# The last two batches' expert slots by one-hot matmuls instead of scatters and a table reload

## The chip, the core and the metric

One core of a Trainium2 chip runs one program. The metric is the device time of one execution in microseconds (us). TensorE, VectorE, ScalarE, GpSimd and SyncE run side by side and meet by semaphores; SyncE and GpSimd issue DMAs.

## What is computed

A decoder layer on x (4 batches x 512 tokens x 512 channels). The first two parts are a linear attention with decay over chunks of 128 tokens and a selective scan (state 16); both end in a layer norm. The third, which the change concerns, sends each token to 8 of 64 experts that take 256 tokens each:

```python
logits = x @ router_weight.T
probs = jax.nn.softmax(logits, axis=-1)
topw, topi = jax.lax.top_k(probs, K)
topw = topw / jnp.sum(topw, axis=-1, keepdims=True)
flat_e = topi.reshape(-1)
oh = jax.nn.one_hot(flat_e, E, dtype=jnp.int32)
pos = jnp.take_along_axis(jnp.cumsum(oh, axis=0), flat_e[:, None], axis=1)[:, 0] - 1
xe = jnp.zeros((E, C, H), x.dtype).at[flat_e, pos].set(x_rep, mode='drop')
gu = jnp.einsum('ech,ehf->ecf', xe, gate_up_proj)
g, u = jnp.split(gu, 2, axis=-1)
h = jax.nn.silu(g) * u
ye = jnp.einsum('eci,eih->ech', h, down_proj)
y_flat = jnp.where(valid[:, None], ye[flat_e, jnp.minimum(pos, C - 1)], 0.0)
y = jnp.sum(y_flat.reshape(-1, K, H) * topw.reshape(-1, K)[..., None], axis=1)
```

A slot is the pair of expert and place, expert x 256 + pos; the kernel needs for each of the 16384 slots the number of the token that sits in it.

## The kernel before

The program is two blocks. `mixers` does attention, scan and routing batch by batch; `experts` then loops over 64 experts, gathers each expert's 256 token rows with indirect DMAs by the list `tokens` (128 partitions x 64 experts x 2), multiplies, and adds the result to the output rows with indirect DMAs. A block change waits until every engine has finished and drained (L143 in the profile).

In `mixers` each batch b has four chunks c of 128 tokens, and each chunk has eight units k of the scan, numbered n through all batches. The order of the work on every engine is written out by hand, in the same loop over b and c, with work of the attention and of the batch before put between the units. Per unit: GpSimd makes the scan's input (`inputs`, L1035), ScalarE its decays (`decays`, L799), VectorE scans (`scan`, L1226) and multiplies by the output coefficients (L1232), TensorE sums over the states (`sum_states`, L396). GpSimd may be two units ahead of VectorE's scan: `inputs(n)` waits for the first half of `scan(n - 2)` and for the sum of unit n - 3. The last sum of a chunk is taken from PSUM by `take_y` (L1240) at the first unit of the next chunk, and the last one at the end.

Routing of batch b - 1 runs inside chunks 0 and 1 of batch b: logits, `shift_logits`, `choose` (the eight best), `count_places` (places by matmuls), `find_slots` (the 8 slot numbers + 1 of each token, largest first) and `tell_slots` (slots as integers for the scatter). GpSimd's `scatter` (L1140) then writes token numbers into `slot_table` in DRAM, 32 indirect DMAs a batch, one per unit from chunk 2 on and through the first two chunks of the next batch. In batch 3 (the last) it sends the rest of batch 1 in chunks 0 and 1 and 14 of batch 2 in chunks 2 and 3; three more come ahead of the row roots of the tail and 15 behind them.

The last batch's own routing is the tail of `mixers`: sums, norms and logits, `choose`, `count_places`, and `split_slots` (L1374 to L1399): slot numbers are split into a high and a low part of 16 values, one-hots of both are made by VectorE (L1390, eight operations in four pieces), ScalarE multiplies the low ones by the token number (L1021), TensorE multiplies them (L558), and VectorE picks the blocks that belong together. SyncE stores the result (L763, `last_slots`). In `experts` SyncE loads `slot_table` and `last_slots`, VectorE merges them (L1838 to L1844), TensorE transposes the table (L1704), and a cast (L1847) makes `tokens`, for which GpSimd's first gather (L1634) waits. A slot without a token points to a spare row.

## Time and profile before

| | us |
|---|---|
| median of 3 runs | 1346.63 (1346.26 to 1353.73) |
| profiled execution | 1349.46 |
| its span, first to last instruction | 1347.6 |
| busy: TensorE, VectorE, ScalarE, GpSimd | 1138.9, 1100.1, 853.8, 1003.9 |

The profile is of one execution; its times count from the span's start. A line of a time line is start, duration, engine, line of the kernel, operation, what it writes from what, shape and count; in brackets stands how long the engine was idle before it and who ended that. PE is TensorE, DVE VectorE, ACT ScalarE, POOL GpSimd, SP SyncE; a q behind an engine's name is its queue's instruction rather than the engine's work. Batch 3's chunk 2 begins near 683.2 us, its chunk 3 near 720.6; the tail begins near 757.3; `experts` begins at 801.04.

### The profile page before, as it was taken

What the parts mean: (1) busy time and instruction counts of PE and PEld (TensorE: products, weight loads), DVE (VectorE), ACT (ScalarE), POOL (GpSimd) and SP (SyncE); (2) the same over time, 40 slices, a digit from 0 to 9 for tenths busy, and PEclk for the clock granted to TensorE, in tenths of its full rate; (3) what the DMA queues carried; (4) which work ended last, traced back from release to release, by engine and by line L of the source; (5) the groups of instructions that cost most, each with busy time, mean ns of one, the idle gap of its engine ahead of it and who ended that gap; (6) DMA issues with size and microseconds to landing.
All of it is one profiled execution on the core that took longest, in us unless ns stands there. A gap on an engine that the chain in (4) does not pass through costs nothing. (4 is left out here: it accounts for less than half of the span.)

```text
span 1347.6 us, 19321 instructions
## 1 busy us (share of the span) xinstructions
PE 1138.9 (85%) x6389; PEld 757.4 (56%) x6389; DVE 1100.1 (82%) x1536; ACT 853.8 (63%) x1536; POOL 1003.9 (74%) x796
## 2 busy tenths in 40 slices
PE   7489997898979779967887718999999999999950
PEld 2234443354424434433443418999999999999940
DVE  2379988989968799878798566998888989898846
ACT  5474585734756444847345326888878888888843
POOL 0778768777899997999988744777777777777644
PEclk9698887997889789878978658999999999999985
DMA  6525425323242432163133306999999999999978
GB/s 244 140 72 191 110 65 145 99 70 83 49 111 61 124 84 51 46 154 106 38 83 102 98 13 208 302 315 305 308 304 306 305 313 301 313 301 311 285 138 326
DMA packets 97490, 235.26 MB, mean 175 GB/s; under 512 B 20704, under 2 KB 21216, under 8 KB 96752
## 3 DMA queue, kind: packets, MB, share of 16 engines
q1 hardware_dynamic: 65648, 162.66, 39.5%
q0 software_dynamic: 31744, 71.37, 22.3%
q8 instruction: 52, 0.85, 0.3%
q14 instruction: 46, 0.38, 0.1%
HBM read 147.48 MB, written 52.94 MB: 149 GB/s over the span
## 5 line engine op out<-in xcount | busy, mean ns | idle before, releaser
L1226 DVE TENSOR_TENSOR_SCAN hst<-hst,dbu 128x512 f32<-128x512 f32 x256 | 299.2, 1214 | 97.1 <-POOL dbu L1035 71.8
L1035 POOL TENSOR_TENSOR dbu<-rep,bc 128x1024 f32<-128x1024 f32 x128 | 301.8, 2360 | 64.1 <-PE y_ps L396 35.3
L1642 POOL DMA_INDIRECT sum_rows<-ye,tokens x128 | 205.5, 1606 | 98.4 <-ACT ye L1721 75.6
L396 PE MATMUL y_ps<-dbu,cs 128*32 128x512 f32 x512 | 167.8, 741 | 70.3 <-DVE dbu L1232 62.6
L799 ACT ACTIVATE hst<-rep,small_sb 128x512 f32<-128x512 f32 x256 | 165.9, 685 | 56.8 <-DVE dbu L1232 51.5
L1634 POOL DMA_INDIRECT xe<-x_rows,tokens x128 | 150.6, 1176 | 61.4 <-issue 37.8
L434 PE MATMUL ring<-first_raw,xT 128*128 128x512 f32 x384 | 176.7, 604 | 0.5 <-DVE x2T L1314 0.5
L1232 DVE TENSOR_TENSOR dbu<-hst,bc 128x1024 f32<-128x1024 f32 x128 | 156.7, 1224 | 4.4
L1684 PE MATMUL low<-xh,w1h 128*128 128x256 f32 x512 | 150.5, 294 | 0.0
L1684 PE MATMUL low<-xh,w1l 128*128 128x256 f32 x512 | 145.3, 284 | 0.0
L1684 PE MATMUL low<-xl,w1h 128*128 128x256 f32 x512 | 145.2, 284 | 0.0
L1797 DVE TENSOR_TENSOR w1l<-first_raw,w1h 128x1024 fp32r<-128x1024 f32 (+1 forms) x128 | 117.0, 955 | 9.2 <-ACT w1h L1739 0.4
L434 PEld LDWEIGHTS ring<-first_raw,xT 128*128 128x128 f32 x384 | 69.3, 190 | 96.4 <-issue 96.4
L1140 POOL DMA_INDIRECT slot_table<-tok_i,idx_s x96 | 100.0, 1041 | 18.9 <-issue 18.1
L1790 DVE TENSOR_TENSOR xl<-turn,xh 128x512 fp32r<-128x512 f32 x128 | 82.7, 686 | 34.2 <-ACT xh L1731 33.4
L1739 ACT ACTIVATE w1h<-first_raw 128x1024 fp32r<-128x1024 f32 (+1 forms) x128 | 101.0, 844 | 8.0 <-PEq L143 8.0
L1684 PEld LDWEIGHTS low<-xl,w1h 128*128 128x128 f32 x512 | 98.6, 193 | 0.0
L396 PEld LDWEIGHTS y_ps<-dbu,cs 128*32 128x32 f32 x512 | 20.7, 118 | 138.6 <-DVE dbu L1232 78.7
L1684 PEld LDWEIGHTS low<-xh,w1h 128*128 128x128 f32 x512 | 98.5, 192 | 0.1
L1684 PEld LDWEIGHTS low<-xh,w1l 128*128 128x128 f32 x512 | 98.4, 192 | 0.0
L455 PEld LDWEIGHTS ring<-qT,kT 32*128 32x128 f32 x512 | 52.3, 296 | 70.1 <-ACT qT L774 36.3
L455 PE MATMUL ring<-qT,kT 32*128 32x128 f32 x512 | 60.9, 407 | 26.2 <-ACT kT L774 26.2
(198 smaller groups left out, 2680.0 us busy)
## 6 DMA issues: line engine op xcount, KB each, us to landing
first_raw<-in_gate_up SPq DMA_DIRECT2D x64, 768.0 KB, 9.8
rep<-made SPq DMA_DIRECT2D x256, 128.0 KB
second_raw<-in_down SPq DMA_DIRECT2D x64, 256.0 KB, 5.1
bc<-bc_rows SPq DMA_DIRECT2D x64, 128.0 KB, 3.2
second_raw<-in_down SPq DMA_DIRECT2D x64, 128.0 KB, 7.2
rows<-sum_rows SPq DMA_DIRECT2D x16, 512.0 KB, 8.9
sum_rows<-x2T SPq DMA_DIRECT2D x1, 4608.0 KB, 17.2
xT<-in_x_turned SPq DMA_DIRECT2D x16, 256.0 KB, 3.0
```

The costliest lines, as they stand in the source:

```text
L396: ins = pe.matmul(y_ps[rows, :], sel, dbu[:, n % WORK, g, :], start=(k == 0), stop=(k == QUADS - 1))
L434: ins = pe.matmul(ps[:, :], xT[:, t % 2, k, :], wqkv[:, "qkv".index(name), k, :], start=(k == 0), stop=(k == KD - 1))
L455: ins = pe.matmul(ps[:, g * P:(g + 1) * P], kT[r * HD:(r + 1) * HD, g, :], qT[r * HD:(r + 1) * HD, g, :], start=True, stop=True)
L799: act.activation(hst[:, at % HBANKS, :], rep[:, i % 2, g, 0, :], ACT.Exp, scale=a_sc[:, 4 * m + 2 * half + g, k:k + 1]).then_inc(da_ready, 1)
L1035: pool.tensor_tensor(dbu[:, n % WORK, :, :], rep[:, i % 2, :, 1, :], bc[:, k, 0, :].unsqueeze(1).broadcast_to([P, 2, T]), ALU.mult).then_i ...
L1226: dve.tensor_tensor_scan(h, h, dbu[:, n % WORK, i, :], 0.0, ALU.mult, ALU.add).then_inc(scanned, 1)
L1232: dve.tensor_tensor(dbu[:, n % WORK, :, :], hst[:, first:first + 2, :], bc[:, k, 1, :].unsqueeze(1).broadcast_to([P, 2, T]), ALU.mult).the ...
L1634: pool.indirect_dma_start(xe[:, e % RAW, j, :], None, x2_dram, bass.IndirectOffsetOnAxis(ap=tokens[:, e, j:j + 1], axis=0))\
L1642: pool.indirect_dma_start(sum_dram[e % SUMS], bass.IndirectOffsetOnAxis(ap=tokens[:, e, j:j + 1], axis=0), ye[:, e % YE, j, :], None, comp ...
L1684: ins = pe.matmul(dst, w[:, s, k, at:at + P], x[:, s, k, :], start=(k == 0 and n == 0), stop=(k == KD - 1 and n == 2))
L1739: act.activation(w1h[:, e % 2, :, cols], w1[:, e % RAW, :, cols], ACT.Copy).then_inc(w1h_ready, 1)
L1797: dve.tensor_tensor(w1l[:, e % 2, :, cols], w1[:, e % RAW, :, cols], w1h[:, e % 2, :, cols].bitcast(F32), ALU.subtract).then_inc(w1l_ready, 1)
```

## The change

Slots of batches 0 and 1 are still scattered to `slot_table`. Those of batches 2 and 3 don't go through DRAM any more. A slot number splits into a row of 128 (place mod 128) and a column of 128 (expert x 2 + place / 128), which is the layout of `tokens`. For 128 tokens and each of the 8 choices VectorE makes a one-hot of the column and one of the row, ScalarE multiplies the row's by the token number + 1, and eight accumulating 128x128 matmuls put the numbers where `tokens` wants them.

- Batch 2: `number_slots` at the end of chunk 1 of batch 3 in the place of `tell_slots`; for its four tiles of 128 tokens one-hots behind units 1 and 4 of chunk 2 and 0 and 3 of chunk 3 (`HOT_AT`); ScalarE scales two units later, TensorE multiplies three units later, VectorE adds the result to the list four units later (`add_slots`). These one-hots compare with `count16`, read with a step of zero over the 8 choices.
- The table of batches 0 and 1 is loaded by SyncE in chunk 2 of batch 3, made float by VectorE, transposed by TensorE and added like the others.
- Batch 3: `find_slots`, `number_slots` and `place_last` in the tail. Its one-hots compare with `count8`, the counts laid out eight times each. Empty slots get spare rows by two operations, and `tokens` is ready in SBUF when the block ends.
- `experts` begins with the gathers. GpSimd scatters nothing in chunks 2 and 3 of batch 3 or in the tail.
- Of the constants, `lane` is no longer loaded, and the table is cleared to zero.

```diff
+HOT_AT = ((2, 1), (2, 4), (3, 0), (3, 3))
+HOTS = {SLOT_COUNT * (B - 1) + UNIT * c + k: j for j, (c, k) in enumerate(HOT_AT)}
+
+
+def hots_due(n, later=0):
+
+    return (HOTS[n - later],) if n - later in HOTS else ()
 
...
+        hot = acc[:, :, :].rearrange("p m t -> p (m t)").bitcast(F16).rearrange("p (i h s k) -> p i h s k", i=2, h=2, k=TOPK)
+        hot_last = (bc[:, :, :, :].rearrange("p q a t -> p (q a t)").bitcast(F16)
+                    .rearrange("p (j h s k) -> p j h s k", j=NT, h=2, k=TOPK))
+        count8 = xT[:, 0, :, :].rearrange("p k n -> p (k n)").bitcast(F16).rearrange("p (s k) -> p s k", k=TOPK)
+        tokens_f = tokens[:, :, :].bitcast(F32)
+        tab_i, tab_f = u_sb[:, 2, 0:P].bitcast(I32), u_sb[:, 2, P:2 * P]
...
-            def place_tokens(i):
-                ps = to_fill(pe, f"slots{i}")
...
+            def place_tokens(j):
+                pe.wait_ge(lows_numbered, j + 1)
+                ps = to_fill(pe, f"slots{j}")
+                for k in range(TOPK):
+                    ins = pe.matmul(ps[:, 0:P], hot[:, j % 2, 1, :, k], hot[:, j % 2, 0, :, k],
+                                    start=(k == 0), stop=(k == TOPK - 1))
+                ins.then_inc(fill_sem(f"slots{j}"), 1)
+
+            def turn_table():
+                pe.wait_ge(table_float, 1)
+                ps = to_fill(pe, "table")
+                pe.transpose(ps[:, 0:P], tab_f, ident).then_inc(fill_sem("table"), 1)
+
+            def place_last():
+                ps = to_fill(pe, "slots_last")
+                for j in range(NT):
+                    pe.wait_ge(lows_numbered, NT + j + 1)
+                    for k in range(TOPK):
+                        ins = pe.matmul(ps[:, 0:P], hot_last[:, j, 1, :, k], hot_last[:, j, 0, :, k],
+                                        start=(j == 0 and k == 0), stop=(j == NT - 1 and k == TOPK - 1))
+                ins.then_inc(fill_sem("slots_last"), 1)
...
                     sum_states(n + 4)
+                    for j in hots_due(n + 4, 3):
+                        place_tokens(j)
                     if back and c == 1:
                         count_places(b - 1)
...
                     sum_states(n + 6)
+                    for j in hots_due(n + 6, 3):
+                        place_tokens(j)
+                    if last and c == 2:
+                        turn_table()
...
-            for i in range(2):
-                place_tokens(i)
+            place_last()
...
+                        if c == 2 and k == 1 and last:
+                            sp.wait_ge(scattered, 16 * NT * TOPK * (B - 2))
+                            sp.dma_start(tab_i, table_dram[0:SLOTS, 0].rearrange("(n p) -> n p", p=P)).then_inc(table_loaded, 16)
...
-            sp.wait_ge(slots_ready, 2)
-            sp.dma_start(last_dram.rearrange("(g p l) -> p g l", p=P, l=ROW), slots_of[:, :, :]).then_inc(slots_stored, 16)
-            sp.wait_ge(slots_stored, 16)
...
+            def number_lows(at, lows):
+                act.wait_ge(hots_made, at + 1)
+                col = C_TOK + NT * (B - 2) + at
+                act.activation(lows, lows, ACT.Copy, scale=cs[:, col:col + 1]).then_inc(lows_numbered, 1)
...
                     decays(n + 3)
+                    for j in hots_due(n + 3, 2):
+                        number_lows(j, hot[:, j % 2, 1, :, :])
...
+            for j in range(NT):
+                number_lows(NT + j, hot_last[:, j, 1, :, :])
...
-                        if b and c >= 2 and UNIT * c + k >= 2 * UNIT + 2:
+                        if b and not last and c >= 2 and UNIT * c + k >= 2 * UNIT + 2:
...
-            scatter(B - 2, sent, sent + 3)
             for j in range(NT):
                 row_root(j)
-            scatter(B - 2, sent + 3, NT * TOPK)
-            pool.wait_ge(scattered, 16 * NT * TOPK * (B - 1))
+            pool.wait_ge(scattered, 16 * NT * TOPK * (B - 2))
...
-            def split_slots():
...
+            def number_slots(b, own):
+                own.settle()
+                own.step(dve.tensor_scalar(slot_i[:, 0, :, :], idxf[:, 0, :, :], float(P - 1), None, ALU.add))
+                own.settle()
+                own.step(dve.tensor_scalar(slot_i[:, 1, :, :], slot_i[:, 0, :, :], 7, None, ALU.arith_shift_right))
+                own.step(dve.tensor_scalar(slot_i[:, 2, :, :], slot_i[:, 0, :, :], P - 1, None, ALU.bitwise_and))
+                own.settle()
+                own.step(dve.tensor_scalar(place_of[:, 0, :, :], slot_i[:, 1, :, :], -1.0, None, ALU.add))
+                dve.tensor_copy(place_of[:, 1, :, :], slot_i[:, 2, :, :]).then_inc(placed, 1)
+                assert own.n == PLACE_STEPS, own.n
+
+            def make_hots(j, hots, count):
+                for h in range(2):
+                    ins = dve.tensor_tensor(hots[:, h, :, :], place_of[:, h, j, :].unsqueeze(1).broadcast_to([P, P, TOPK]),
+                                            count, ALU.is_equal)
+                ins.then_inc(hots_made, 1)
+
+            def number_tokens(j):
+                dve.wait_ge(placed, 1)
+                if j >= 2:
+                    full(dve, f"slots{j - 2}")
+                make_hots(j, hot[:, j % 2], count16[:, :].unsqueeze(2).broadcast_to([P, P, TOPK]))
+
+            def add_slots(use, done):
+                ps = full(dve, use)
+                if done:
+                    taken(dve, done)
+                dve.tensor_tensor(tokens_f, ps[:, 0:P].rearrange("p (e j) -> p e j", j=CJ), tokens_f, ALU.add)\
+                    .then_inc(drain_sem(use), 1)
+
+            def place_last(own):
+                own.settle()
+                dve.wait_ge(placed, 2)
+                for j in range(NT):
+                    make_hots(j, hot_last[:, j], count8)
+                taken(dve, f"slots{NT - 1}")
+                ps = full(dve, "slots_last")
+                spares = key[:, 0:2, :].rearrange("p j e -> p (j e)").rearrange("p (e j) -> p e j", j=CJ)
+                own.step(dve.tensor_tensor(tokens_f, ps[:, 0:P].rearrange("p (e j) -> p e j", j=CJ), tokens_f, ALU.add))
+                own.settle()
+                own.step(dve.scalar_tensor_tensor(out=spares, in0=tokens_f, scalar=0.0,
+                                                  in1=cs[:, C_SPARE:C_SPARE + CJ].unsqueeze(1).broadcast_to([P, EXPERTS, CJ]),
+                                                  op0=ALU.is_equal, op1=ALU.mult))
+                own.settle()
+                dve.scalar_tensor_tensor(out=tokens[:, :, :], in0=tokens_f, scalar=-1.0, in1=spares,
+                                         op0=ALU.add, op1=ALU.add).then_inc(tokens_ready, 1)
+
...
                     scan(n + 3)
+                    for j in hots_due(n + 3):
+                        number_tokens(j)
+                    for j in hots_due(n + 3, 4):
+                        add_slots(f"slots{j}", f"slots{j - 1}" if j > 1 else "table" if j else None)
+                    if last and c == 2:
+                        dve.wait_ge(table_loaded, 16)
+                        dve.tensor_copy(tab_f, tab_i).then_inc(table_float, 1)
...
                     scan(n + 7)
-                    if back and c == 1:
+                    for j in hots_due(n + 7):
+                        number_tokens(j)
+                    for j in hots_due(n + 7, 4):
+                        add_slots(f"slots{j}", f"slots{j - 1}" if j > 1 else "table" if j else None)
+                    if last and c == 2:
+                        add_slots("table", "slots0")
+                    if back and c == 1 and not last:
                         tell_slots(b - 1, chain["route"])
-                    if t == 0:
-                        dve.wait_ge(lane_loaded, 16)
-                        dve.tensor_copy(clear, lane).then_inc(zeroed, 1)
+                    if c == 1 and last:
+                        number_slots(b - 1, chain["route"])
...
+            dve.tensor_copy(count8, cs[:, C_COUNT:C_COUNT + P].unsqueeze(2).broadcast_to([P, P, TOPK]))
             chain["route"] = shift_logits(B - 1)
             choose(B - 1, chain["route"])
-            assert chain["route"].n == LAST_STEPS, chain["route"].n
-            split_slots()
+            find_slots(B - 1, chain["route"])
+            number_slots(B - 1, chain["route"])
+            place_last(chain["route"])
...
-            dve.wait_ge(table_loaded, 16)
...
-            dve.tensor_copy(tokens[:, :, :].rearrange("p e j -> p (e j)"), turn_ps[0][:, 0:P]).then_inc(tokens_ready, 1)
...
```

## Rows read from the trace of the kernel before

**Rows 1.** Stretches: start:end, length, busy (x instructions) of PE, PEld, DVE, ACT, POOL, clock, DMA.

```profile
683.20:720.60 37.40, 35.08 (x160) 16.38 (x156) 33.94 (x36) 17.95 (x29) 32.78 (x26) 0.81 0.30 71
...
683.20:757.30 74.10, 60.97 (x284) 27.06 (x280) 66.69 (x68) 34.88 (x53) 63.67 (x52) 0.78 0.34 91
```

**Rows 2.** Time line of chunks 2 and 3, VectorE's waits.

```profile
709.95 2.35 DVE L1226 TENSOR_TENSOR_SCAN hst<-hst,dbu 128x512 f32<-128x512 f32 x2 [1.24 <-ACT hst L799]
...
717.00 2.35 DVE L1226 TENSOR_TENSOR_SCAN hst<-hst,dbu 128x512 f32<-128x512 f32 x2 [1.85 <-POOL dbu L1035]
...
738.63 2.35 DVE L1226 TENSOR_TENSOR_SCAN hst<-hst,dbu 128x512 f32<-128x512 f32 x2 [0.87 <-POOL dbu L1035]
...
757.29 0.75 DVE L1240 SCALAR_TENSOR_TENSOR y<-u_sb,small_sb,y_ps 128x512 f32<-128x512 f32 x1 [2.03 <-PE y_ps L396]
```

**Rows 3.** Time line from the counted places to the first gather.

```profile
781.38 0.42 DVE L1374 SCALAR_TENSOR_TENSOR x2T<-ring,chose 128x256 f32<-128x256 f32 x1 [0.48 <-PE ring L546]
...
801.04 1.57 ACT L1739 ACTIVATE w1h<-first_raw 128x1024 fp32r<-128x1024 f32 x2 [8.03 <-PEq L143]
...
805.45 1.74 POOL L1634 DMA_INDIRECT xe<-x_rows,tokens  x1 [15.62 <-DVE tokens L1847]
```

**Rows 4.** Line 143, the block change: duration ns min/median/max, first and last start us.

```profile
L143 POOLq DRAIN  x1: 7911/7911/7911, 792.9 to 792.9; - x1
...
L143 SPq COMPARE_BRANCH  x1: 38/38/38, 798.1 to 798.1; - x1
```

**Rows 5.** Time line, scatter issues of batches 1 and 2.

```profile
679.10 0.96 POOL L1140 DMA_INDIRECT slot_table<-tok_i,idx_s  x1 [0.30 <-issue]
...
738.76 1.01 POOL L1140 DMA_INDIRECT slot_table<-tok_i,idx_s  x1 [0.17 <-issue]
```

**Rows 6.** Time line of the tail, ahead of the first row's root.

```profile
762.11 0.18 DVE L1481 BATCH_NORM_AGGREGATE mv<-st 128x2 f32<-128x6 f32 x1
762.17 0.95 POOL L1140 DMA_INDIRECT slot_table<-tok_i,idx_s  x1 [0.30 <-issue]
```

**Rows 7.** Groups of VectorE's instructions, 776 to 806 us: count, busy us, mean ns, idle.

```profile
L1390 DVE TENSOR_TENSOR bc<-x2T,cs 128x1024 f16<-128x1024 int32 x8 | 9.2, 1218 | 0.0
```

**Rows 8.** Time line in chunk 1, and line 1336: duration ns min/median/max, first and last start.

```profile
661.30 2.35 POOL L1035 TENSOR_TENSOR dbu<-rep,bc 128x1024 f32<-128x1024 f32 x1
...
661.63 2.31 DVE L1323 TENSOR_TENSOR x2T<-x2T,small 128x256 f32<-128x256 f32 x1
...
L1336 DVE TENSOR_TENSOR x2T<-x2T,small x4: 424/850/1281, 292.8 to 780.5; 128x256 f32<-128x256 f32 x4
```

**Rows 9.** Time line, GpSimd's other work in chunk 2.

```profile
692.25 1.26 POOL L1057 TENSOR_TENSOR y<-y,x 128x512 f32<-128x512 f32 x1
...
709.39 2.48 POOL L1107 TENSOR_TENSOR rot<-qk,cs 128x512 f32<-128x512 f32 x2 [1.92 <-ACT qk L774]
```

**Rows 10.** A group of ScalarE's in `experts`, and two lines of the time line.

```profile
L1739 ACT ACTIVATE w1h<-first_raw 128x1024 fp32r<-128x1024 f32 x13 | 13.8, 1060 | 8.0 <-PEq L143 8.0
...
786.34 1.01 PE L558 MATMUL ring<-bc 128*128 128x128 f16 x8 [4.99 <-ACT bc L1021]
...
804.88 0.29 DVE L1847 CAST tokens<-turn 128x128 int32<-128x128 f32 x1 [0.57 <-PE turn L1704]
```

**Rows 11.** Time line, `find_slots` and `tell_slots` of batch 2.

```profile
676.47 0.43 DVE L1342 SCALAR_TENSOR_TENSOR x2T<-ring,chose 128x256 f32<-128x256 f32 x1
...
678.65 0.60 DVE L1354 MAX8 idxf<-x2T 128x8 f32<-128x64 f32 x4
...
683.08 0.18 DVE L1364 SCALAR_TENSOR_TENSOR idx_s<-idxf 128x32 int32<-128x32 f32 x1
```

**Rows 12.** The tail: VectorE's wait for the logits, and two groups.

```profile
775.94 0.42 DVE L1312 TENSOR_REDUCE small<-ring 128x4 f32<-128x256 f32 x1 [9.05 <-PE ring L528]
...
L1379 DVE TENSOR_TENSOR x2T<-x2T 128x256 f32<-128x256 f32 x1 | 0.4, 412 | 0.0
...
L1382 DVE TENSOR_SCALAR x2T<-x2T 128x256 int32<-128x256 int32 x1 | 0.3, 293 | 0.1
```

189 lines of the change are left out of this document (79 added, 110 removed).

## The prediction

> **What bounds the kernel now.** I read the table of stretches first [rows 1]: the reader is to see that in the last two chunks of the fourth batch (683.20 to 757.30 us) VectorE and GpSimd are both near full (66.69 and 63.67 us of 74.1) and ScalarE half empty, so that VectorE work added there lengthens the stretch unless it falls into a wait. The time line of that stretch shows how little wait there is: VectorE stands still 1.24 us for ScalarE, 1.85 and 0.87 us for GpSimd [rows 2], 3.96 us together. At the end of the mixers stand 2.03 us for TensorE [rows 2]; they belong to the last sum and don't shrink. Then I read the tail as a chain. The places of the last batch are counted at 781.38 us, the first gather of the experts is issued at 805.45 [rows 3]: 24.07 us of pure latency, everything behind it waits. In it are one-hot parts of 128x1024, a store, a reload and a block change, whose rows show who comes last: SyncE is through at 798.1 us, but GpSimd's drain, which begins behind its last scatters at 792.9, lasts 7.911 us, to 800.8 [rows 4]; the first instruction of the next block starts at 801.04 [rows 3]. So the third batch's scatters in the tail set the block's end, by 2.7 us.
>
> **Removed.** (a) In the stretch, 14 scatter issues of GpSimd, each 1.01 us with 0.17 us ahead of it [rows 5]: 14 x 1.18 = 16.5 us. This gives back only what VectorE waited for GpSimd: 1.85 + 0.87 us. (b) 18 scatter issues in the tail. Three stand ahead of the first row's root: its statistics are there at 762.29 us, and an issue holds GpSimd from 762.17 to 763.12 [rows 6]. The root, the norm and the turns of the rows follow from it, so I count 0.65 us gained (0 to 0.83). (c) The old split, store, reloads and table merge: all inside the 24.07 us. ScalarE's wait on routed and the copy of the lane constants lie far from any late engine: nothing.
>
> **Added in the stretch.** Four times (units 1 and 4 of chunk 2, 0 and 3 of chunk 3) VectorE makes two one-hots of 128x1024. The nearest row is the old split, the same operation and size: 1.218 us, 9.2 us for eight, so 2.4 us a pair [rows 7]. But both inputs lie in SBUF, and this trace shows what that costs beside GpSimd: a VectorE product of 128x256 that is asked for at 661.63, inside a GpSimd product from 661.30 to 663.65, takes 2.31 us and ends 0.29 us behind that; one of the same size and kind takes 0.424 us alone and up to 1.281 behind a shorter GpSimd product [rows 8]. So a pair costs 2.4 us plus the rest of the running GpSimd product, plus a whole one if a second is ready and gets in between. GpSimd's product for unit n+2 waits for the first scan of unit n, so right behind a scan the next is mostly not ready; its other work decides. Pair one meets the gate of 1.26 us that GpSimd begins at 692.25 [rows 9], just as VectorE is through with unit 1: 3.7 us. Pair two finds GpSimd waiting for ScalarE's keys, 1.92 us [rows 9]: 2.4. Pair three meets some 0.5 us of a product that now comes later, and the decayed queries, which have the gate's shape: 4.2. Pair four: without scatters GpSimd has nothing to do until the next scan: 2.4. Sum 12.7 us; bounds 9.6 (no meeting) and 28.5 (two whole 2.35 us products at each pair, 4 x 7.1).
>
> Five adds into the token list are 128x128 from PSUM, by the old cast 0.29 us each [rows 10]; the one for slots3 stands ahead of the last take, inside the 2.03 us, so 4 x 0.29 = 1.2. The table's copy to float has the same shape: 0.3. number_slots has five small operations for the three it replaces, at 0.18 us each [rows 11]: +0.4. ScalarE's four scalings are 1.06 us each (128x1024) [rows 10]; it is idle more than half of the stretch, and behind them on its queue stand decays that wait for a later scan, so nothing; without that cover 4.2 us. TensorE's 32 products of 128 columns are 8 in 1.01 us [rows 10], 4.0 us; it gets as much air from the later scans, so nothing, but in chunk 2 it is busy 35.08 of 37.4 us [rows 1], and up to 2 us could show. Both operands of these products are read in steps of eight, those of the old ones were dense; no row shows what that costs, and at twice the time each the tail would be 1.0 us longer. SyncE's new wait on the scatters of the first two batches holds up the next turned input and the step copies behind it, but the last of those is issued at 679.10 us [rows 5], 4 us before chunk 2 begins; the table's load then has three units of scans until VectorE asks for it. Nothing.
>
> The stretch: 12.7 + 1.2 + 0.3 + 0.4 - 3.96 = **+10.6 us**.
>
> **The new tail, from the same event.** find_slots takes 2.78 us (676.47 to 679.25), number_slots about 1.0 [rows 11]; eight one-hots 9.2 [rows 7], with GpSimd now idle; the last scaling 1.06, its eight products 1.01, three operations of 128x128 3 x 0.29 [rows 10], handovers about 0.4. The block then ends on VectorE, since GpSimd's drain begins near 768 us and is over long before: 0.25 us from the old drain's end to the next block's first instruction, and 0.28 us from the cast's end (805.17) to the first gather [rows 3, 4, 10]. Sum 16.9 us against 24.07: **-7.2 us**, and -0.65 us from the roots. SyncE's stores and GpSimd's wait are over by then. The copy that makes count8, 1.2 us, stands where VectorE waits 9.05 us for the logits [rows 12]: nothing.
>
> For the eight one-hots of the tail there is a lower bound: VectorE takes 0.293 us for 256 elements in one form and 0.412 in another [rows 12], so some forms stream two elements at a time; 0.12 us per 256 is 0.48 us each, 3.9 us over eight. I take the upper end, since the row nearest to them is the same operation.
>
> Sum: 10.6 - 7.2 - 0.65 = +2.8 us. The profiled execution took 1349.46 us (span 1347.6, 1.9 us around it) and would take 1352.2; it lies 2.8 us above the median of the runs, so the forecast of the median is 1346.63 + 2.8 = 1349.4 us.
>
> **Rivals.** 1. *Faster one-hots in the tail*, by the bound above: only there is the constant laid out element by element in 16 bits, like the one-hots; the four pairs in the stretch read a repeated one. 1349.4 - 3.9 = 1345.5 us. For it: the two durations at one size; against it: no form with two inputs shows it in this trace. The Trainium skill ("VectorE: DVE Perf Modes", The perf-mode tier table) gives tensor_tensor this second speed when all operands are 16-bit in SBUF; no run here has shown it.
>
> 2. *Hidden work*: GpSimd, not VectorE, sets the stretch's pace, and the 16.5 us it loses cover all that VectorE gains. Then the stretch adds nothing, and the tail alone counts: 1346.63 - 7.85 = 1338.8 us. For it: the two waits for GpSimd; against it: they are 2.7 us of 74.
>
> 3. *Slower, by the shared way to SBUF*: each pair meets a GpSimd product at its start and another between its halves, 28.5 instead of 12.7 us, so 1349.4 + 15.8 = 1365.2 us. It decides when three of the four pairs pay it (some 11 us more, 1360). For it: the wait at 661.63; against it: GpSimd's own wait for the scan.
>
> **Chances.** Forecast 0.42, rival 1 0.32, rival 2 0.16, rival 3 0.10. A measurement of this kernel tells a change from none at about 1%: below 1333.2 or above 1360.1 us. The forecast and rivals 1 and 2 lie inside (0.90); rival 2 with the faster one-hots comes to 1334.9, close to the edge, from which I take 0.02 for faster; of rival 3 about 0.02 falls short of 1360, which leaves 0.08 for slower. So faster 0.02, same 0.90, slower 0.08. The range goes from 1338 (rival 2) to 1358 (the forecast with half of rival 3's price) and leaves out about 2 in 10.
>
> **What would show it.** The pairs in the stretch as VectorE operations of 128x1024 that last well over 1.22 us where a GpSimd product overlaps them; the last take_y some 10 us later, VectorE's waits for GpSimd gone; at the block change GpSimd's drain over early and the next block's first instruction within 0.3 us of VectorE's last; 16.9 us (13 by rival 1) from the first operation of find_slots to the first gather; from there to the end the same 542.1 us as before (1347.6 - 805.45). The forecast is wrong if that last distance changes, if GpSimd's drain still comes last, if TensorE's projections of chunk 2 slow down because the scans before them come later, or if the pairs cost one of the bounds.

## The result: 1354.6 us, within 1% of before, and the profile after

The changed kernel took 1354.63 us (median of 5 runs, 1353.24 to 1355.95) beside 1349.17 us of the kernel before (5 runs, 1346.26 to 1353.73): ratio 1.0044, 95% interval 1.0024 to 1.0064. Run once more, on another occasion, it gave 1351.42 beside 1349.45 us: 1.0018, 1.0000 to 1.0035. The first interval leaves 1 out, the second only just reaches it; by the bound of 1% both are no change, and both lie inside the range of 1338 to 1358. The profiled execution took 1355.95 us (span 1354.1).

To see where time went, both traces are cut at the same events. Times are starts; a scan is taken at its second step (L1232 before, L1278 after). The last two columns are second profiles of both kernels, from the experiments below.

| stretch | forecast | before | after | difference | second profiles: before, after, difference |
|---|---|---|---|---|---|
| start to the second unit's scan | 0 | 62.07 | 66.52 | +4.45 | 62.49, 62.74, +0.25 |
| from there to batch 3's chunk 2 | 0 | 623.48 | 623.87 | +0.39 | 624.09, 624.44, +0.35 |
| chunks 2 and 3, to the last scan | +10.6 | 68.49 | 78.14 | +9.65 | 68.49, 77.37, +8.88 |
| last scan to the first gather | -7.85 | 51.41 | 41.73 | -9.68 | 51.54, 42.35, -9.19 |
| first gather to the end | 0 | 542.15 | 543.84 | +1.69 | 542.69, 542.70, +0.01 |
| span | +2.8 | 1347.6 | 1354.1 | +6.5 | 1349.3, 1349.6, +0.3 |

The change itself is in the third and fourth lines, and there it pays for itself almost to the tenth: -0.03 us in the first pair of profiles, -0.31 in the second. Part of this is TensorE's clock, as the part on the prediction shows. Of the second line's 0.39 and 0.35 us, 0.27 are `number_slots`, which stands at the end of chunk 1. The 6.5 us between the first two profiles are mostly the start.

The stretches of lines three and four as the table of stretches has them, for before (start:end, length, busy us and instructions of PE, PEld, DVE, ACT, POOL, granted clock, DMA share, GB/s):

```profile
685.55:754.04 68.49, 56.70 (x272) 25.98 (x270) 63.14 (x64) 31.27 (x48) 61.51 (x48) 0.79 0.31 84
754.04:805.45 51.41, 21.49 (x106) 17.15 (x106) 28.18 (x58) 18.20 (x31) 25.45 (x32) 0.51 0.18 57
```

and for after:

```profile
690.39:768.53 78.14, 63.89 (x299) 29.49 (x295) 76.77 (x77) 36.76 (x54) 50.47 (x34) 0.80 0.26 74
768.53:810.26 41.73, 23.11 (x105) 16.98 (x105) 22.68 (x64) 14.25 (x17) 5.63 (x14) 0.56 0.20 66
```

In the stretch VectorE's busy time grows from 63.14 to 76.77 us of a stretch that grows by 9.65; GpSimd issues 14 scatters less, 48 to 34 instructions, and its busy time falls by only 11.0 us. In the tail GpSimd falls from 25.45 to 5.63 us. The one-hot pairs and who runs beside them, time line of after, VectorE:

```profile
696.89 3.52 DVE L1427 TENSOR_TENSOR acc<-place_of,count 128x1024 f16<-128x1024 f16 x2
...
713.62 2.45 DVE L1427 TENSOR_TENSOR acc<-place_of,count 128x1024 f16<-128x1024 f16 x2
...
732.02 4.98 DVE L1427 TENSOR_TENSOR acc<-place_of,count 128x1024 f16<-128x1024 f16 x2
...
750.70 2.44 DVE L1427 TENSOR_TENSOR acc<-place_of,count 128x1024 f16<-128x1024 f16 x2
...
771.77 0.75 DVE L1286 SCALAR_TENSOR_TENSOR y<-u_sb,small_sb,y_ps 128x512 f32<-128x512 f32 x1 [1.83 <-PE y_ps L403]
```

and GpSimd:

```profile
694.77 2.35 POOL L1083 TENSOR_TENSOR dbu<-rep,bc 128x1024 f32<-128x1024 f32 x1 [0.42 <-DVE hst L1272]
697.08 2.25 POOL L1105 TENSOR_TENSOR y<-y,x 128x512 f32<-128x512 f32 x1
...
713.94 1.05 POOL L1110 TENSOR_SCALAR rms<-ssq 128x1 f32<-128x1 f32 x1
715.07 1.41 POOL L1112 TENSOR_TENSOR rms<-rms,half_sb 128x1 f32<-128x1 f32 x1
...
731.37 2.35 POOL L1083 TENSOR_TENSOR dbu<-rep,bc 128x1024 f32<-128x1024 f32 x1
733.68 2.24 POOL L1176 TENSOR_TENSOR qTd<-qT,dmask 128x512 f32<-128x512 f32 x1
```

Two pairs take 2.45 and 2.44 us: they meet no more than the last 0.25 us of a GpSimd product, and the first of them two operations of one element per partition. The other two begin inside a GpSimd product and meet the next one too: 3.52 and 4.98 us. GpSimd pays too: the gate and the decayed queries take 2.25 and 2.24 us, where [rows 9] has 1.26 for the gate, and the two small operations at 713.94 take 1.05 and 1.41 us, where the same two lines take 0.19 and 0.55 at 756.88. The waits of [rows 2] for ScalarE and GpSimd are gone; the last take, 757.29 in [rows 2], is at 771.77 us.

The tail of after, time line from the one-hots to the first gather:

```profile
797.92 4.90 DVE L1427 TENSOR_TENSOR bc<-place_of,xT 128x1024 f16<-128x1024 f16 x8
799.25 4.76 ACT L919 ACTIVATE bc<-bc,cs 128x1024 f16<-128x1024 f16 x4 [9.22 <-DVE bc L1427]
...
800.54 7.66 PE L575 MATMUL ring<-bc 128*128 128x128 f16 x32 [6.44 <-ACT bc L919]
808.31 0.29 DVE L1452 TENSOR_TENSOR tokens<-ring,tokens 128x128 f32<-128x128 f32 x1 [5.48 <-PE ring L575]
...
809.55 1.58 ACT L1822 ACTIVATE w1h<-first_raw 128x1024 fp32r<-128x1024 f32 x2 [5.54 <-PEq L149]
...
810.26 1.07 POOL L1720 DMA_INDIRECT xe<-x_rows,tokens  x1 [26.90 <-POOLq L149]
```

Against [rows 3] the distance from the counted places (794.24, L1388) to the first gather fell from 24.07 to 16.02 us. Eight one-hots take 4.90 us instead of 9.2 [rows 7]; but then VectorE waits 5.48 us for TensorE, whose 32 products take 7.66 us. At the block change (line 149; duration in ns min/median/max, first and last start)

```profile
L149 POOLq DRAIN  x1: 5484/5484/5484, 783.2 to 783.2; - x1
```

GpSimd's drain now begins at 783.2 and is over by 788.7, where [rows 4] has it end last, at 800.8. The next block starts 0.30 us after VectorE's last operation ends (808.96 + 0.29, then 809.55), and the gather 0.71 us later.

### The profile page after: what moved, and what is told of

It is laid out like the page before. It is cut to its first block and busy times, and to the rows that moved or that the text cites. A ratio compares the mean times of both kernels' runs of the same rounds, so it can differ in the third digit from the quotient of the medians.

```text
span 1354.1 us, 19365 instructions
## 1 busy us (share of the span) xinstructions
PE 1149.5 (85%) x6421; PEld 760.4 (56%) x6421; DVE 1108.9 (82%) x1559; ACT 856.0 (63%) x1528; POOL 974.1 (72%) x764
## 5 line engine op out<-in xcount | busy, mean ns | idle before, releaser
L1278 DVE TENSOR_TENSOR dbu<-hst,bc 128x1024 f32<-128x1024 f32 x128 | 156.7, 1224 | 4.4
L1758 PE MATMUL turn<-cs,xe 128*128 128x128 f32 x512 | 69.2, 279 | 11.8 <-DMA xe<-x_rows,tokens 11.5
```

The costliest lines, as they stand in the source:

```text
L1278: dve.tensor_tensor(dbu[:, n % WORK, :, :], hst[:, first:first + 2, :], bc[:, k, 1, :].unsqueeze(1).broadcast_to([P, 2, T]), ALU.mult).the ...
L1758: ins = pe.transpose(turn_ps[j][:, k * P:(k + 1) * P], xe[:, e % RAW, j, k * P:(k + 1) * P], ident)
```

## The experiments

Two theories were to be told apart at each of four places: the start, the tail's products, the stretch, and the experts' half. 

**The start.** The first difference between the two traces comes long before anything was meant to change: ScalarE waits for the load of wo at the end of the set-up, 3.86 us before and 7.62 after. The diff takes one small load off SyncE's queue right behind that of wo.

`lane_back`, the changed kernel with such a load put back:

```diff
             sp.dma_start(wo_sb[:, :, :], wo.rearrange("p (k n) -> p k n", k=KD)).then_inc(w_loaded["o"], 16)
+            sp.dma_start(x2T[:, 1, 2 * P:3 * P], consts[:, 0:P]).then_inc(lane_loaded, 16)
...
```

> The changed kernel with one small load (128x128 f32, nobody reads it) put back on SyncE's queue between the load of wo and the copies of steps, where the kernel before loads its lane numbers. Theory A (the start's loss comes from the removed load: it kept the copies of steps half a microsecond off wo's load, and without it they crowd each other): ScalarE's wait for wo ends near 56.5 us again instead of 60.9, the fourth unit of scans starts near 75 us instead of 78.9, and the time falls by about 3.7 us, to some 1351. Theory B (how fast wo lands is chance, different from one execution to the next): the wait for wo ends anywhere between 56 and 61, and the times, compared in five rounds, are those of the changed kernel within 1 us.

`lane_later`, the kernel before with its lane load moved from there to the fourth unit:

```diff
-            sp.dma_start(lane, consts[:, C_END:]).then_inc(lane_loaded, 16)
...
+                        if k == 3 and t == 0:
+                            sp.dma_start(lane, consts[:, C_END:]).then_inc(lane_loaded, 16)
```

> The kernel before with the load of its lane numbers moved some units later on SyncE's queue, so that the copies of steps follow wo's load directly, as in the changed kernel. Theory A (crowding at the start): ScalarE waits for wo until about 61 us, the time is 3.7 us longer than before's, 1352.9. Theory B (chance): no difference from before within 1 us.

Measured: lane_back 1350.83 us beside 1350.27 of before (ratio 1.0004, 0.9988 to 1.0021), its wait 4.19 us: as theory A has it. lane_later 1349.11 us (0.9992, 0.9974 to 1.0009): its wait is 7.89 us, as theory A has it, and its time isn't longer, as theory B has it. So both kernels were profiled again:

> The kernel before once more, for a second profile of it. Theory A (the removed load sets the wait at the start): ScalarE's wait for wo is about 4 us again. Theory B (chance): anything between 4 and 8. For the experts' half, from the first gather to the end: 542.2 us in the first profile of before, 543.8 to 546.5 in those of the changed kernel and of its two dense variants; if the change itself makes that half longer, this one stays near 541 to 542; if it is chance, it may be anywhere from 540 to 547.

> The changed kernel once more, for a second profile and for times beside the others here. Theory A: the wait for wo is 7 to 8 us again; theory B: anything between 4 and 8. First gather to end: 543 to 547 us if the change makes the experts' half longer, 540 to 547 if it is chance. Time 1354.6 within 1.5.

The second profile of the kernel before, ScalarE's time line, the load of wo still followed by the lane load:

```profile
56.88 2.56 ACT L785 ACTIVATE second_raw<-second_raw,small_sb 128x512 f32<-128x512 f32 x4 [6.92 <-DMA second_raw<-in_wo]
```

It waited 6.92 us, the changed kernel 6.97. As a statement on the wait theory A falls: the wait is as long with the lane load in place. The second unit's scan started at 60.1 to 66.7 us over the first ten profiles, 62.07 and 62.49 in the two of before, 66.52 and 62.74 in the two of after: two executions of one kernel differ by 3.8 us here, and the 4.45 us of the first pair are mostly chance. Not settled is whether the removed load makes a late start more frequent: the three profiles with a small load behind that of wo start at 60.1, 62.1 and 62.5 us, the eleven without one at 61.2 to 66.7. The runs of lane_later bound the mean cost for the kernel before: 1.2 us, by the upper end of the interval.

**The tail's products.** `dense`: the last batch's one-hots pair by pair, so that each product reads neighbouring addresses; the compares then read the slot numbers with a step of 0 and the counts in a row:

```diff
-                    .rearrange("p (j h s k) -> p j h s k", j=NT, h=2, k=TOPK))
+                    .rearrange("p (j h k s) -> p j h k s", j=NT, h=2, k=TOPK))
...
-                        ins = pe.matmul(ps[:, 0:P], hot_last[:, j, 1, :, k], hot_last[:, j, 0, :, k],
+                        ins = pe.matmul(ps[:, 0:P], hot_last[:, j, 1, k, :], hot_last[:, j, 0, k, :],
...
-                    make_hots(j, hot_last[:, j], count8)
+                    for h in range(2):
+                        ins = dve.tensor_tensor(hot_last[:, j, h, :, :], place_of[:, h, j, :].unsqueeze(2).broadcast_to([P, TOPK, P]),
+                                                count16[:, :].unsqueeze(1).broadcast_to([P, TOPK, P]), ALU.is_equal)
...
```

> The changed kernel with the last batch's one-hots laid out pair by pair, so that each product's two operands stand in neighbouring addresses instead of every 16 bytes (the compare then reads the slots with a step of 0 and the counts in a row). Theory A (the products set the tail's end because their operands are strided): they take about 0.13 us each as in [rows 10], the wait for TensorE behind the last one-hot shrinks from 5.48 us to what the last scaling (1.15) and eight products (1.0) leave, about 2.4, and positions to first gather takes about 13.0 instead of 16.0 us. Rival (the products are slow because TensorE has its low clock and loads weights each time, whatever the layout): spacing stays 0.24 us, nothing changes. Both leave open whether the compare keeps 0.68 us with a step of 0 in its fastest direction; at 1.21 us each it would be 9.7 us for the eight and the gain would be spent on it: positions to first gather about 17.

Its time line, and below it the table of stretches from the first product to the last for dense and for after; the last line of after is its first group of products among the scans (with three other products at its ends):

```profile
794.11 9.17 DVE L1449 TENSOR_TENSOR bc<-place_of,count 128x1024 f16<-128x1024 f16 x8
...
804.52 1.03 PE L575 MATMUL ring<-bc 128*128 128x128 f16 x8 [1.24 <-ACT bc L919]
805.66 0.29 DVE L1455 TENSOR_TENSOR tokens<-ring,tokens 128x128 f32<-128x128 f32 x1 [2.38 <-PE ring L575]
...
807.61 1.07 POOL L1723 DMA_INDIRECT xe<-x_rows,tokens  x1 [29.58 <-POOLq L149]
```

```profile
797.80:805.60 7.80, 4.12 (x32) 3.06 (x32) 5.49 (x5) 3.44 (x3) 0.00 (x0) 0.50 0.00 0
```

```profile
800.54:808.30 7.76, 7.66 (x32) 4.56 (x32) 2.29 (x4) 3.36 (x3) 0.00 (x0) 0.50 0.00 0
716.51:718.57 2.06, 2.06 (x11) 1.46 (x10) 2.02 (x3) 2.05 (x3) 2.06 (x2) 1.00 0.00 0
```

Theory A holds for the products: 32 take 4.12 us instead of 7.66, both at a granted clock of 0.50 (1.2 GHz), and the wait behind the last one-hot is 2.38 us. The rival falls by a second row too: among the scans of after eight strided products take 2.06 us at a granted clock of 1.00 (2.4 GHz), no less than a quarter of the 7.66. But a compare whose slot operand is read with a step of 0 takes 1.15 us again (9.17 / 8): counted places to first gather 790.43 to 807.61, 17.2 us, the other end of the expectation. 1354.76 us (1.0026, 1.0010 to 1.0041).

`dense_moving`: only the one-hots of the columns, TensorE's moving operand, are dense.

```diff
-                        ins = pe.matmul(ps[:, 0:P], hot_last[:, j, 1, :, k], hot_last[:, j, 0, :, k],
+                        ins = pe.matmul(ps[:, 0:P], hot_last[:, j, 1, :, k], hot_dense[:, j, 0, k, :],
...
```

> As the run with dense operands, but only the moving operand (the one-hots of the columns) is dense, the stationary one keeps its step of 16 bytes. If the moving operand's step costs the time, a matmul falls from 0.41 us to about 0.13 to 0.2 and the load of weights stays at 0.143; if the stationary one costs it, the matmuls stay near 0.24 us apart.

```profile
800.80:807.10 6.30, 4.27 (x32) 3.29 (x32) 3.89 (x5) 3.44 (x3) 0.00 (x0) 0.50 0.00 0
```

```profile
797.65 1.23 DVE L1450 TENSOR_TENSOR bc<-place_of,count 128x1024 f16<-128x1024 f16 x1
798.79 0.68 DVE L1452 TENSOR_TENSOR bc<-place_of,xT 128x1024 f16<-128x1024 f16 x1
...
807.11 0.29 DVE L1457 TENSOR_TENSOR tokens<-ring,tokens 128x128 f32<-128x128 f32 x1 [2.42 <-PE ring L577]
```

32 products in 4.27 us: the moving operand's step of 16 bytes costs the time, the stationary one's next to nothing. From the first one-hot to the first gather this tail takes 11.4 us (797.65 to 809.06), after's 12.3 (797.92 to 810.26), dense's 13.5 (794.11 to 807.61). Its one time, 1357.44 us, can't show 0.9 us.

`tail_fast`: ScalarE scales the columns and turns them pair by pair as it writes.

```diff
-                number_lows(NT + j, hot_last[:, j, 1, :, :])
...
+                act.activation(cols_last[:, j, :, :], hot_last[:, j, 0, :, :].rearrange("p s k -> p k s"), ACT.Copy,
+                               scale=cs[:, col:col + 1]).then_inc(lows_numbered, 1)
...
```

> The changed kernel with ScalarE scaling the one-hots of the columns instead of those of the rows, and writing them pair by pair into a tile of their own, so that TensorE's moving operand is dense while the compares keep their layout. Theory A (only the moving operand's step makes the products slow, and the products set the tail's end): eight compares stay at 4.9 us, products take about 1.0 us for eight, the wait behind the last compare falls from 5.48 to about 2.4 us, and positions to first gather takes about 13.0 instead of 16.0 us; the time falls by 3 us, to 1351.6. Rival (ScalarE's read with a step of 16 bytes takes twice its 1.15 us): the scalings set the end, four at 2.3 us, and the tail stays at about 16 us.

```profile
796.23 4.90 DVE L1432 TENSOR_TENSOR bc<-place_of,xT 128x1024 f16<-128x1024 f16 x8
797.55 8.27 ACT L1074 ACTIVATE acc<-bc,cs 128x1024 f16<-128x1024 f16 x4 [9.23 <-DVE bc L1432]
...
805.88 1.07 PE L577 MATMUL ring<-acc,bc 128*128 128x128 f16 x8 [0.96 <-ACT acc L1074]
807.06 0.29 DVE L1457 TENSOR_TENSOR tokens<-ring,tokens 128x128 f32<-128x128 f32 x1 [5.94 <-PE ring L577]
```

The rival holds: a scaling that reads every 16 bytes takes 2.1 us, four 8.27, and the tail stays at 12.8 us from the first one-hot (796.23 to 809.01). 1353.45 us (1.0035, 1.0016 to 1.0053). Each of the three engines is fast on one layout and slow on the other, so the price moves with the layout; it isn't the same everywhere (from the first one-hot to the first gather 11.4 us in dense_moving, 13.5 in dense).

**The stretch.** `fast_stretch`: the counts for the four pairs written out, eight times each, so that all operands of the compare are neighbouring 16-bit values.

```diff
-                make_hots(j, hot[:, j % 2], count16[:, :].unsqueeze(2).broadcast_to([P, P, TOPK]))
+                make_hots(j, hot[:, j % 2], count_s)
...
+                        dve.tensor_copy(count_s, cs[:, C_COUNT:C_COUNT + P].unsqueeze(2).broadcast_to([P, P, TOPK])).then_inc(counted8, 1)
...
```

> The changed kernel with the counts for the four pairs in the scans written out beforehand, eight times each in 16 bits side by side (one copy of about 1.2 us at the end of batch 3's second chunk), as the tail has them: every operand of the compare then has neighbouring 16-bit values. Theory A (the pairs' rate is a matter of the counts' step, and the pairs lie on the path that sets the end): each compare takes 0.69 instead of 1.21 to 2.77 us, the pairs 5.5 instead of 13.4, the last scan ends some 6.7 us earlier and the time is about 1348. Rival 1 (the waits that the pairs had absorbed, 3.96 us, come back): only 3 us are gained, 1351.7. Rival 2 (the compares share a way to memory with GpSimd, whatever their rate): they stay at 1.2 to 2.8 us and nothing is gained.

```profile
700.43 2.46 DVE L1429 TENSOR_TENSOR acc<-place_of,x2T 128x1024 f16<-128x1024 f16 x2
...
716.11 1.38 DVE L1429 TENSOR_TENSOR acc<-place_of,x2T 128x1024 f16<-128x1024 f16 x2
...
734.11 4.30 DVE L1429 TENSOR_TENSOR acc<-place_of,x2T 128x1024 f16<-128x1024 f16 x2
...
752.11 1.84 DVE L1429 TENSOR_TENSOR acc<-place_of,x2T 128x1024 f16<-128x1024 f16 x2
```

Two pairs now take 1.38 and 1.84 us instead of 2.45 and 2.44, those that meet GpSimd still 2.46 and 4.30: 9.98 us for the four where after has 13.39. The stretch from chunk 2 to the last scan is 74.8 us instead of 77.4 to 78.1, 2.5 to 3.3 less; the copy of the counts, 0.69 us (L1576), stands ahead of the stretch and takes some of that back. The time is 1348.65 us (0.9990, 0.9973 to 1.0008), 2.8 under again_after's 1351.42, but the two intervals overlap, so the times alone don't show the gain. It has rival 1's size, yet of VectorE's old waits none came back (a new one, 0.39 us for TensorE, stands at 730.39); it is what the pairs themselves lost, 3.41 us. Theory A's rate, 0.69 us each, is reached by the pair that meets little more than GpSimd's small operations, and rival 2 holds in part for the two that meet its products: the faster rate doesn't free a compare from the GpSimd product beside it.

`in_waits`: no pairs in the scans at all. Batch 2's are made in the tail, in VectorE's wait for the logits, and add into the same bank. A second change rides along: of the last batch's four groups the two last ones have dense columns.

```diff
-HOTS = {SLOT_COUNT * (B - 1) + UNIT * c + k: j for j, (c, k) in enumerate(HOT_AT)}
+HOTS = {}
+DENSE = ((0,), (2, 3))
...
+                for n in range(2 * NT):
+                    if n == 1:
+                        count_places(B - 1)
+                    i, j = divmod(n, NT)
+                    pe.wait_ge(lows_numbered, n + 1)
                     for k in range(TOPK):
+                        ins = pe.matmul(ps[:, 0:P], lows_of(i, j)[:, :, k], moving_of(i, j)[:, k, :],
+                                        start=(n == 0 and k == 0), stop=(n == 2 * NT - 1 and k == TOPK - 1))
...
+            dve.wait_ge(placed, 1)
+            dve.wait_ge(counted8, 1)
+            make_pairs(0)
...
```

> The changed kernel with batch 2's four pairs taken out of the scans and made in the tail, where VectorE waits 6.4 us for the logits; ScalarE scales them behind the exponents, TensorE multiplies the first group before the places are counted and the others behind it, while VectorE looks up the places, and all eight groups add into one bank. Of the last batch's one-hots the columns of its last two groups (and of batch 2's first) are written dense. Theory A (the stretch's pairs cost the end their whole 9 us, and the tail has waits that take them for nothing): the scans of batch 3 end about 8.5 us earlier relative to their start (last scan 69 to 70 us after that of the third chunk's first unit, as in before, instead of 77.4 to 78.1), the tail is up to 1.5 us shorter, and the time is some 9 us under the changed kernel's 1351.4 to 1354.6: 1342 to 1345, faster than both. Rival 1 (the waits absorbed by the pairs come back): 4 us less of it, 1347. Rival 2 (the tail's waits are not free: TensorE or ScalarE is late for the last batch): the tail gets up to 5 us longer, 1347 to 1350.

```profile
683.96:749.36 65.40, 55.04 (x271) 25.68 (x267) 63.26 (x66) 32.08 (x50) 46.75 (x34) 0.81 0.34 94
749.36:790.96 41.60, 29.61 (x137) 22.19 (x137) 28.95 (x71) 18.29 (x21) 7.77 (x13) 0.51 0.19 61
```

1340.68 us beside 1347.30 of before: 0.9947, 0.9929 to 0.9965. The stretch falls to 65.4 us, below before's 68.49, and the tail, with eight more one-hots and 32 more products in it, stays at 41.6. So the pairs and their adds had cost the end 12.0 to 12.7 us (77.37 and 78.14 less 65.40), and taking the scatters out of the stretch gives at most 3.1 (68.49 less 65.40; 0.8 of it stands at a wait for TensorE near the end, 0.71 us in before and none here). The tail's two changes can be told apart by its parts. From the last take to the counted places it is 24.29 us (752.61 to 776.90), 0.3 more than in again_after, whose granted clock there was 0.50 as well (23.99): that is what the eight compares cost. From the counted places to the first gather it is 14.06 us instead of 16.02, against 15.1 in dense_moving and 17.2 in dense: with strided columns in the first two groups and dense ones in the last two the wait behind the last one-hot is 2.42 us, and only two of the eight compares are slow. In the tail, who waits is seen in the time line:

```profile
761.70 0.27 POOL L1156 TENSOR_SCALAR shift<-mv,rstd 128x1 f32<-128x1 f32 x1
...
762.93 1.61 POOL L1129 TENSOR_TENSOR rstd<-rstd,half_sb 128x1 f32<-128x1 f32 x1
...
764.64 1.34 POOL L1156 TENSOR_SCALAR shift<-mv,rstd 128x1 f32<-128x1 f32 x1
...
766.02 0.81 ACT L919 ACTIVATE x<-x,shift,rstd 128x512 f32<-128x512 f32 x1 [2.73 <-POOL shift L1156]
...
771.34 0.42 DVE L1375 TENSOR_REDUCE small<-ring 128x4 f32<-128x256 f32 x1 [3.00 <-PE ring L550]
...
789.01 0.29 DVE L1479 TENSOR_TENSOR tokens<-ring,tokens 128x128 f32<-128x128 f32 x1 [2.42 <-PE ring L593]
```

GpSimd's last root and shift, 0.55 and 0.27 us for the row ahead, take 1.61 and 1.34 beside the compares, and ScalarE's last norm waits 2.73 us for them. `after_roots` lets the compares begin only behind them; in_waits ran again beside it (`in_waits_b`).

```diff
             dve.wait_ge(counted8, 1)
+            dve.wait_ge(rstd2_ready, B + NT - 1)
             make_pairs(0)
```

> The run in_waits with one wait more: VectorE begins batch 2's compares only when GpSimd has finished the last row's root and shift. In in_waits these two ops took 1.61 and 1.34 us beside the compares, where they take 0.55 and 0.27 alone, and the logits hang on them. Theory A (a compare with two operands holds GpSimd's tensor ops up, whatever its rate): with nothing beside them they take 0.55 and 0.27 again, ScalarE's last norm starts about 2 us earlier behind the third, the wait for the logits ends 1.5 to 2 us earlier behind the last scan, and the tail from the last scan to the first gather is about 40 us instead of 41.6. Rival (the two ops were slow for another reason): nothing moves, 41.6 us.

> The run in_waits once more, beside after_roots on the same chip: theory A has it about 1.6 us longer than that run; the time is 1340.7 within 1.5. The last scan to the first gather takes 41.6 us again, and GpSimd's last root and shift 1.6 and 1.3 us.

```profile
767.09 0.55 POOL L1129 TENSOR_TENSOR rstd<-rstd,half_sb 128x1 f32<-128x1 f32 x1
...
767.74 0.27 POOL L1156 TENSOR_SCALAR shift<-mv,rstd 128x1 f32<-128x1 f32 x1
...
768.04 0.81 ACT L919 ACTIVATE x<-x,shift,rstd 128x512 f32<-128x512 f32 x1 [0.59 <-POOL shift L1156]
768.13 1.23 DVE L1451 TENSOR_TENSOR rep<-place_of,count 128x1024 f16<-128x1024 f16 x1 [1.18 <-POOL shift L1156]
...
774.86 0.42 DVE L1375 TENSOR_REDUCE small<-ring 128x4 f32<-128x256 f32 x1 [1.29 <-PE ring L550]
```

Root and shift take 0.55 and 0.27 us: theory A's mechanism is shown. Its price was too high: the last norm comes 2.1 us sooner behind the third (1.89 instead of 4.02 us), but the logits only 0.64 us sooner behind the last scan (21.34 instead of 21.98), since TensorE works through the rows ahead of the last anyway; last scan to first gather is 40.95 us instead of 41.60 and 41.58. 1339.09 us (0.9913, 0.9888 to 0.9938), in_waits_b 1339.37 (0.9943, 0.9922 to 0.9963). Both versions beat both kernels, clear of noise though within the bound of 1%; which of the two is faster the times can't say (after_roots ran 6 times, in_waits_b 12).

**The experts' half.** From the experts' first product to the end it took 530.2 and 530.8 us in the profiles of before and 528.3 in lane_later; 533.0 and 531.5 in those of after, up to 535.4 in its variants. `dram_kept` puts one scratch tensor, which the change dropped, back where it lay in memory ahead of the experts' sums:

```diff
+    last_dram = nc.dram_tensor("last_slots", [SLOTS], F32, kind=scratch).ap()
     sum_dram = [nc.dram_tensor(f"sum_rows{i}", [NTOK + CAP, D], F32, kind=scratch).ap() for i in range(SUMS)]
...
+                sp.dma_start(last_dram.rearrange("(p n) -> p n", p=P), zeros[:, 0:P]).then_inc(last_stored, 16)
...
```

> The changed kernel with the scratch tensor of the last batch's slots declared again where the kernel before has it (one store of zeros keeps it), so that the sums behind it in memory lie where they did. The first product of the experts to the end took 528.3 to 530.8 us in three profiles of the kernel before and its variant, and 531.3 to 535.4 in seven of the changed kernel and its variants. Theory M (the sums' place in memory makes the gathers and adds of the experts slower): 528 to 531 here, and the time about 2.5 us under the changed kernel's. Rival (chance, or another part of the change): 531 to 535, and the changed kernel's time.

Inconclusive: 528.6 us in its profile, as theory M has it, but 1352.26 us over its runs (1.0036, 1.0019 to 1.0054), no less than after. With or without the tensor, the experts' half of a kernel like after can be short (528.6 here, 530.5 in after_roots) or long.

## Why the prediction was right, and where it wasn't

**The class and the sum.** No change within 1% was forecast at 0.90, +2.8 us as the likeliest; measured +5.5 and +2.0 us. The two stretches that the sum is made of give -0.03 and -0.31 us in the traces instead of +2.75. So it was close, with two errors in the tail that partly cancel and with a share of TensorE's clock for which the sum had no term: without that share, 1.5 us in the first pair and 1.6 in the second, the two stretches would give +1.5 and +1.3 (an estimate from the rows below).

**Stretch: +10.6 forecast, +9.65 and +8.88 measured.** The working holds term by term. Pairs 12.7 forecast, 13.39 measured as 3.52, 2.45, 4.98, 2.44 against 3.7, 2.4, 4.2, 2.4: the two that were to meet GpSimd's gate and decayed queries did, the other two met next to nothing. The four adds lengthen the stretch by 0.2 us each instead of 0.29, since the scan behind each starts before the add's end, and `number_slots` (0.4 forecast) falls into the line before. The waits for ScalarE and GpSimd, 3.96 us, were all absorbed. The second profile of after is 0.77 us shorter by the clock: its last output projection took 4.26 us at a granted clock of 0.86, against 5.86 at 0.63 in the first, and VectorE didn't wait for it, against 0.68 us in the first and 0.71 in before. The Trainium skill ("GPSIMD Engine Reference", 1. Specifications) says that GpSimd's SBUF interface contends with VectorE instructions that have two SBUF inputs; the trace agrees, on both sides: 4.98 us for two compares, 2.25 for a gate that takes 1.26 alone [rows 9]. Rival 2 falls: GpSimd lost 16.5 us of scatters and the end got at most 3.1 of it (in_waits). Rival 3 falls: two pairs of four met a product, none two whole ones.

**Tail: -7.2 forecast; 24.07 became 16.02 us, 0.9 less than the 16.9 forecast, by two terms that were both wrong.** The one-hots were put at 9.2 us, the upper end (rival 1's sum takes 3.9 us off them, which leaves 5.3, though the text calls 3.9 their time); they take 4.90. Rival 1's rate was about right, and so is the rule behind it (the Trainium skill, "VectorE: DVE Perf Modes", Mode 2×_1P, which asks for 16-bit operands with a step of one): 0.68 us with counts written out, 1.15 to 1.23 in dense and dense_moving, where one operand is read with a step of 0. The products were put at 1.01 us behind the last scaling, with 1.0 more if strided operands should double them. They did double (7.66 / 32 = 0.24 us against 1.01 / 8 = 0.13 in [rows 10]). The weak step is the one after: at 1.9 us for eight against 1.2 for two one-hots the products no longer hide behind the compares, TensorE becomes the engine that sets the tail's pace, and VectorE waits 5.48 us. So of the 4.3 us that the faster one-hots saved the products took 3.4 back. dense shows the forecast's own tail, one-hots at 9.17 and products at 1.03: 17.2 us against 16.9. On the step itself the Trainium skill ("SBUF — State Buffer", Door 1) counts 16-byte lines, wants at least two hits in each, and gives 8 bf16 as the reach of a free step; here a step of 8 values of 16 bits, one hit in each 16 bytes, nearly doubled the moving operand's time, and that measurement decides.

**Ahead of the tail: -0.65 forecast, -1.62 measured.** From the last take to the counted places went from 24.09 to 22.47 us, but only 0.2 of it comes from the roots. The first row's root starts 5.37 us behind the last take instead of 6.19; the later ones now wait for VectorE's statistics, and TensorE's last 16 products for the logits start 0.22 us sooner (14.88 us behind the take instead of 15.10). The rest is the clock that these 16 products met. The table of stretches from the first of them to the logits, for before, after and again_after:

```profile
772.39:775.94 3.55, 3.52 (x17) 3.33 (x16) 0.00 (x0) 1.88 (x2) 2.76 (x3) 0.50 0.02 2
```

```profile
786.66:788.70 2.04, 2.00 (x17) 1.86 (x16) 0.01 (x1) 1.78 (x2) 0.00 (x0) 0.96 0.03 10
```

```profile
781.81:785.33 3.52, 3.52 (x17) 3.33 (x16) 0.00 (x0) 1.88 (x2) 0.00 (x0) 0.50 0.17 65
```

At a granted clock of 0.96 instead of 0.50 the logits come 1.5 us sooner. In again_after they don't, and the distance is 23.99 us; there the higher clock fell on the last output projection, as said above, and on the last sum, which took 1.05 us at 0.94 instead of 1.92 at 0.50 and whose take comes 2.38 us behind the last scan instead of 3.25. All eight profiles of after and of its versions with pairs in the scans have the higher clock in one of these two places, the three profiles of before and lane_later in neither. So it may belong to the new rhythm of TensorE's work; that isn't shown, and for the prediction it was luck.

**The block change** went as forecast: GpSimd's drain early, the next block 0.30 us behind VectorE's last operation (0.25 forecast), the first gather 0.71 us later (0.28 forecast).

**What wasn't in the sum.** The start moved the first profile by 4.45 us; the experiments showed that to be mostly chance, but nothing ahead of the result had asked how far two executions of one kernel differ stretch by stretch. Over the runs after lies 5.5 and 2.0 us (in the second case 0 to 4.7) above before, while the stretches it touches come out even. What that is made of stays open. The same gap is in in_waits and in_waits_b: their two stretches gain 12.9 us on those of before, their medians 6.6 and 8.6. Candidates are the long experts' half in some profiles and more late starts without the lane load; lane_back, which has such a load, lies only 0.6 us above before. Neither the cause nor that it belongs to the change is shown.

## What to carry to other kernels

A layout that is fast for one engine is priced for all that read it: here the step of 16 bytes cost TensorE 3.4 of the 4.3 us that dense 16-bit operands had saved VectorE, and whichever engine was spared, another paid. The layout need not be the same throughout: in_waits got the shortest way from the counted places to the first gather with strided columns first, which spare VectorE while it has more to make, and dense ones last, which spare TensorE at the end. When a term gets cheaper, ask again which engine sets the pace, since costs that hid behind the old term come out. And an operation that fits into a wait of the tail is worth more there than spread over a full stretch: the pairs and their adds cost 12 us among the scans, and the same compares 0.3 us in the tail's wait.

## What was not expected of the hardware

At a granted clock of 0.50, 32 products of 128 columns take 4.1 to 4.3 us with a dense moving operand and 7.66 with one read every 16 bytes; the strided ones took as long at a granted clock of 1.00 (8 in 2.06 us). The stationary operand's step shows only in its load, 102 to 152 ns dense and 143 to 170 at that step, hidden beside the products. ScalarE's copy of 128x1024 goes from 1.15 to 2.1 us when it reads at that step and writes densely. And GpSimd's operations of one element per partition are no smaller target than its large ones: 0.27 us became 1.34 beside VectorE's compares, 0.19 became 1.05.
